# Weight rounding, ordering and busy products rearranged in a fused attention and feed-forward kernel

### What is the reference?

```python
# x: (32, 64, 256), ctx_768: (32, 256, 192), 16 heads of 64
x = x + xattn(layernorm(x), ctx_768)
x = x + attn(layernorm(x))
x = x + ffn(layernorm(x))

# xattn: every weight has a rank 32 correction (the "factors")
q = x @ Wq + x @ q_down @ q_up * (q_alpha / 32)      # k, v and the output likewise
out = softmax(q k^T / 8) v over 252 context rows
out = out + softmax(q k_ipa^T / 8) v_ipa over 4 rows # 16 heads each
return out @ Wo + bo + out @ o_down @ o_up * (o_alpha / 32)

# attn: causal, with a relative term from R = X @ Wr + br and b_nd
# ffn: block rounding along K, 32 elements share an exponent, 3 mantissa bits
h = gelu(round(x) @ round(w_fc)^T + b_fc)
return round(h) @ round(w_proj)^T + b_proj
```

### Which lines change?

VectorE's weight units and sums, which stood in steps 2 to 7, stand in steps 2 to 9, mostly behind the copy of the head outputs; the transposes move from steps 8, 8, 10, 12 to 6, 8, 10, 12, and the hidden bias from step 8 to 14. GpSimd's context split and its four weight subtractions wait for given counts of normalisations. The four output factor products stand together in step 4, in other banks. At the start 5 busy products instead of 18 stand ahead of the first factor products and 10 instead of 6 behind them; the first rounding difference of the key weights stands between the two merges. The later key merges stand ahead of the first maxima. SyncE stores and loads the hidden bias rows later.

```diff
@@ -231,7 +231,7 @@
         k_bank, v_bank, s_bank, pt_bank, pv_bank, turn = bank[0], bank[1], bank[2:4], bank[4], bank[5], bank[6:8]
         s_view = [a[:].rearrange("p (b j) -> p b j", b=TB) for a in s_bank]
         wo_bank = [bank[7], bank[1]]
-        lora_bank = dict(zip(MERGES, (bank[n] for n in (0, 1, 2, 3, 4, 5, 4, 5, 6, 7, 6, 7, 7, 6, 7, 6))))
+        lora_bank = dict(zip(MERGES, (bank[n] for n in (0, 1, 2, 3, 4, 5, 4, 5, 6, 7, 6, 7, 0, 1, 6, 7))))
         ipa_bank = [bank[2], bank[7]]
 
         t6, t7 = turn
@@ -349,8 +349,6 @@
             for w, key in ((b_wr, "b_Wr"), (b_wq, "b_Wq"), (b_wk, "b_Wk"), (b_wv, "b_Wv")):
                 sp.dma_start(w[:], d[key]).then_inc(S["ld_b"], 16)
 
-            sp.wait_ge(S["fc_part"], 3)
-            sp.dma_start(fcrow_dram.rearrange("n k p -> k n p"), fc_part[:]).then_inc(S["fcrow_stored"], 16)
             image_values(3)
 
             sp.wait_ge(S["nd_zero"], 2)
@@ -358,14 +356,17 @@
                 for h in range(RB):
                     row = q * RH + h * NB
                     sp.dma_start(b_nd[q][row:row + NB, h, :], d["b_nd"]).then_inc(S["ld_nd"], 16)
+            sp.wait_ge(S["v_full"], STEPS)
+            sp.dma_start(b_wp[:], d["b_Wproj"]).then_inc(S["ld_wp"], 16)
+            sp.wait_ge(S["fc_part"], 3)
+            sp.dma_start(fcrow_dram.rearrange("n k p -> k n p"), fc_part[:]).then_inc(S["fcrow_stored"], 16)
+
+            sp.wait_ge(S["wt_done"], 4)
+            skew(0)
             sp.wait_ge(S["fcrow_stored"], 16)
             sp.wait_ge(S["fcrow_zero"], 1)
             for n in range(3):
                 sp.dma_start(fcrow[32 * n:32 * n + 1, :], fcrow_dram[n:n + 1].rearrange("n k p -> n (k p)")).then_inc(S["fcrow_done"], 16)
-
-            sp.wait_ge(S["v_full"], STEPS)
-            sp.dma_start(b_wp[:], d["b_Wproj"]).then_inc(S["ld_wp"], 16)
-            skew(0)
             skew(1)
             sp.wait_ge(S["y_done"], 1)
             sp.dma_start(out[0:P, :], yo[0][:]).then_inc(S["stored"], 16)
@@ -386,6 +387,8 @@
 
                 low = slice(CR, P)
                 pool.wait_ge(S["ctx_hi_ready"], 2 * t + 2)
+
+                wait(pool, S["p_norm"], 2 * t)
                 pool.tensor_tensor(ctx_lo[t][:], ctx_raw[:, 0, :], ctx_hi[t][:].bitcast(F32), ALU.subtract).then_inc(S["ctx_lo_ready"], 1)
 
                 pool.wait_ge(S["ctx_lo_ready"], t + 1)
@@ -413,6 +416,8 @@
 
                 a, cols, part = weight_piece(f)
                 pool.wait_ge(S["wq_sum"], f + 1)
+
+                pool.wait_ge(S["p_norm"], (4, 6, 10, 12)[f])
                 pool.tensor_tensor(w_q[:, a, cols].rearrange("p (n k) -> p n k", k=BLK), w_raw[:, a, cols].rearrange("p (n k) -> p n k", k=BLK),
                                    w_unit[:, a, part].unsqueeze(2).to_broadcast([P, W_BLOCKS // 2, BLK]), ALU.subtract).then_inc(S["wq_done"], 1)
 
@@ -445,10 +450,8 @@
                     values_low()
                 if i == 3:
                     split_ctx(1)
-                if i in (7, 8):
-                    finish_weights(i - 7)
-                if i in (10, 11):
-                    finish_weights(i - 8)
+                if i in (7, 9, 13, 15):
+                    finish_weights((7, 9, 13, 15).index(i))
 
             stage_b_zeros()
             inverse_root(3, slice(1, 2))
@@ -745,10 +748,10 @@
                     part, src = w[:, j // 2, j % 2], lora_bank[key, j][:]
                 dve.scalar_tensor_tensor(part, src, alpha[:, a:a + 1], part, ALU.mult, ALU.add).then_inc(S["lora_merged"], 1)
 
-            def keys_low(h):
+            def keys_low(h, parts=range(2)):
 
                 cols = slice(h * HALF, (h + 1) * HALF)
-                for k in range(2):
+                for k in parts:
                     dve.wait_ge(S["wk_hi_ready"], 2 * h + k + 1)
                     dve.tensor_tensor(wk_lo[:, k, cols], a_wk[:, h, k], wk_hi[:, k, cols].bitcast(F32), ALU.subtract).then_inc(S["wk_split"], 1)
 
@@ -955,8 +958,9 @@
             scale_alpha()
             ctx_high(0)
             merge("k", 0)
+            keys_low(0, [0])
             merge("k", 1)
-            keys_low(0)
+            keys_low(0, [1])
             first_norm()
             merge("q", 0)
             merge("q", 1)
@@ -966,9 +970,9 @@
             values_low()
             merge("v", 2)
             merge("v", 3)
-            maxima(0)
             merge("k", 2)
             merge("k", 3)
+            maxima(0)
             maxima(1)
             norm(0)
             keys_low(1)
@@ -976,9 +980,6 @@
             for i in range(STEPS):
                 if i:
                     norm(i)
-                if i == 8:
-                    hidden_bias()
-                    lifting_identities()
                 if i == 9:
                     add_bias("a", 0)
                     add_bias("a", 1)
@@ -986,51 +987,51 @@
                     a_residual(0)
                     b_input(0)
                 if i == 13:
+                    r_copy(0)
                     bq_copy(0, 0)
                 if i == 15:
                     bq_copy(0, 1)
                 if i % 2 and i < STEPS - 1:
                     maxima(i + 1)
                     maxima(i + 2)
+                if i % 2 == 0 and i:
+                    head_outputs(i // 2 - 1)
                 if i == 0:
                     merge("q", 2)
                     merge("q", 3)
                     ctx_high(1)
                 if i == 2:
                     weight_units(0)
+                    weight_sums(0)
+                    weight_units(1)
                 if i == 3:
-                    weight_sums(0)
+                    weight_sums(1)
                 if i == 4:
-                    weight_units(1)
-                if i == 5:
-                    weight_sums(1)
-                    weight_units(2)
-                if i == 6:
-                    weight_sums(2)
-                    weight_units(3)
-                if i == 7:
-                    weight_sums(3)
-                if i == 12:
-                    add_bias("b", 0)
-                if i % 2 == 0 and i:
-                    head_outputs(i // 2 - 1)
-                if i == 3:
                     merge("o", 0)
                     merge("o", 1)
-                if i == 4:
+                if i == 5:
                     merge("o", 2)
                     merge("o", 3)
+                if i == 6:
+                    weight_units(2)
+                    weight_transposes(0)
+                if i == 7:
+                    weight_sums(2)
                 if i == 8:
-                    weight_transposes(0)
+                    weight_units(3)
                     weight_transposes(1)
+                if i == 9:
+                    weight_sums(3)
                 if i == 10:
                     weight_transposes(2)
                 if i == 11:
                     bxnT_copy(0)
                 if i == 12:
                     weight_transposes(3)
-                if i == 13:
-                    r_copy(0)
+                    add_bias("b", 0)
+                if i == 14:
+                    hidden_bias()
+                    lifting_identities()
 
             head_outputs(STEPS // 2 - 1)
             a_residual(1)
@@ -1066,8 +1067,8 @@
 
             lora_bank_free = {("v", 2): ("lora_merged", nth("v", 0)), ("v", 3): ("lora_merged", nth("v", 1)),
                               ("k", 2): ("q_done", 1),
-                              ("q", 2): ("lora_merged", nth("k", 2)), ("q", 3): ("lora_merged", nth("k", 3)), ("o", 0): ("ipa_done", 4), ("o", 1): ("q_done", 2),
-                              ("o", 2): ("lora_merged", nth("o", 0)), ("o", 3): ("lora_merged", nth("o", 1))}
+                              ("q", 2): ("lora_merged", nth("k", 2)), ("q", 3): ("lora_merged", nth("k", 3)), ("o", 0): ("k_done", 8), ("o", 1): ("v_done", 9),
+                              ("o", 2): ("q_done", 2), ("o", 3): ("ipa_done", 4)}
 
             def lora_product(key, j):
 
@@ -1140,6 +1141,9 @@
                     pe.wait_ge(S["ctx_split"], t + 1)
 
                 wait(pe, S["k_done"], i - 1 if i < G else i)
+                if i == 8:
+
+                    pe.wait_ge(S["lora_merged"], nth("o", 0))
                 cols = slice(h * P, (h + 1) * P)
                 parts = ((wk_hi[:, 0, cols], ctx_hi[t]), (wk_hi[:, 0, cols], ctx_lo[t]), (wk_lo[:, 0, cols], ctx_hi[t]),
                          (wk_hi[:, 1, cols], ctx_re[t]), (wk_lo[:, 1, cols], ctx_re[t]))
@@ -1163,6 +1167,9 @@
                     pe.wait_ge(S["k_done"], j + 3)
                 else:
                     pe.wait_ge(S["v_done"], j - 1 if j <= G + 1 else j)
+                if j == 9:
+
+                    pe.wait_ge(S["lora_merged"], nth("o", 1))
                 at, cols = slice(tile * P, (tile + 1) * P), half_of(n)
                 parts = ((ctx_hi[t], wv_hi[:, 0, cols]), (ctx_hi[t], wv_lo[:, 0, cols]), (ctx_lo[t], wv_hi[:, 0, cols]),
```

(13 more changed lines are left out.)

### Where does the old version spend its time?

The page is one execution under the profiler, slowest core; times in us unless marked ns, Lnnn a source line. Parts: engine busy times, 40 slices in busy tenths (PEclk is TensorE's granted clock), DMA queues, the critical chain, the costliest instruction groups (busy, mean ns, idle before and its releaser), DMA issues.

```text
span 159.8 us, 3578 instructions; the slowest of 8 cores (157.9 to 159.8 us)
## 1 busy us (share of the span) xinstructions
PE 149.6 (94%) x1386; PEld 107.6 (67%) x1386; DVE 105.5 (66%) x285; ACT 73.6 (46%) x185; POOL 26.5 (17%) x42
## 2 busy tenths in 40 slices
PE   4999999995999999995999989999999999999993
PEld 1334855463576779764789767979937986588492
DVE  0247733889709959999998586562425795981882
ACT  3021554750944726619328375165022354536561
POOL 3141000606010401445200000000070004010100
PEclk9999999999999999999999999999999999999999
DMA  3999999999600007994000025003220350000001
GB/s 86 205 262 277 181 260 260 212 340 287 274 10 0 0 8 172 267 314 205 5 8 6 0 33 234 0 0 133 63 71 4 131 131 4 4 2 2 4 0 66
DMA packets 5318, 18.06 MB, mean 113 GB/s; under 512 B 1227, under 2 KB 1619, under 8 KB 4214
## 3 DMA queue, kind: packets, MB, share of 16 engines
q1 hardware_dynamic: 5302, 17.83, 40.0%
HBM read 16.45 MB, written 1.32 MB: 111 GB/s over the span
## 4 chain that ended last, share of the span: by engine, by line
PE 43%; DVE 19%; DMA 14%; issue 11%; SPq 7%; ACT 3%; POOL 0%; POOLq 0%; DVEq 0%; ACTq 0%
DMA ctx_raw<-in_ctxT 14%; PE bank L1151 6%; PE bank L1222 5%; PE bank L1230 4%; PE bank L1174 4%; PE bank L1290 3%; DVE pr L781 3%; PE bank L1203 3%; PE bank L1317 2%; PE bank L1130 2%; SPq L275 2%; SPq L278 2%; PE bank L1190 2%; DVE negmax L766 2%; DVE w_amax L806 1%
## 5 line engine op out<-in xcount | busy, mean ns | idle before, releaser
L513 ACT ACTIVATE pT<-bank 128x512 f32<-128x512 f32 x16 | 9.6, 601 | 12.9 <-PE bank L1203 12.9
L507 ACT ACTIVATE pr<-bank,negmax 128x252 f32<-128x252 f32 x32 | 14.7, 472 | 0.0
L781 DVE TENSOR_SCALAR pr<-pr,rinv 128x252 f32<-128x252 f32 x32 | 13.4, 460 | 0.6
L491 ACT ACTIVATE v<-bank 128x512 f32<-128x512 f32 (+1 forms) x16 | 9.6, 598 | 8.1 <-PE bank L1174 4.2
L482 ACT ACTIVATE kT<-bank 128x504 f32<-128x504 f32 x16 | 9.6, 598 | 6.6 <-PE bank L1151 6.6
L788 DVE COPY oT<-bank 128x256 f32<-128x256 f32 x8 | 3.4, 423 | 13.3 <-PE bank L1222 13.3
L1203 PE MATMUL bank<-ident,pr 128*128 128x128 f32 x64 | 10.2, 281 | 2.0 <-DVE pr L782 1.9
L432 POOL TENSOR_TENSOR rstd<-var,minus_half 128x1 f32<-128x1 f32 (+1 forms) x4 | 2.5, 618 | 55.2 <-DVE var L676 41.9
L1203 PEld LDWEIGHTS bank<-ident,pr 128*128 128x128 f32 x64 | 7.1, 140 | 6.2 <-DVE pr L782 2.8
L505 ACT ACTIVATE pr<-shift 128x8 f32<-128x8 f32 x16 | 3.4, 215 | 17.0 <-DVE shift L768 17.0
L416 POOL TENSOR_TENSOR w_q<-w_raw,w_unit 128x1024 bf16<-128x1024 f32 x4 | 7.7, 1920 | 21.2 <-DVE w_raw L834 21.2
(11 more groups left out here) (163 smaller groups left out, 350.5 us busy)
## 6 DMA issues: line engine op xcount, KB each, us to landing
w_ipa<-in_W_ipa SPq DMA_DIRECT2D x2, 768.0 KB, 19.1
ctx_raw<-in_ctxT SPq DMA_DIRECT2D x2, 514.0 KB, 14.1
a_wq<-in_Wq SPq DMA_DIRECT2D x2, 512.0 KB, 15.1
a_wv<-in_Wv SPq DMA_DIRECT2D x2, 512.0 KB, 14.6
a_wo<-in_Wo SPq DMA_DIRECT2D x1, 1024.0 KB, 12.0
w_raw<-in_w_fc SPq DMA_DIRECT2D x1, 1024.0 KB, 8.6
w_raw<-in_w_proj SPq DMA_DIRECT2D x1, 1024.0 KB, 10.7
b_wq<-in_b_Wq SPq DMA_DIRECT2D x1, 1024.0 KB, 8.1
```

The source lines that it names most:

```text
L491: act.activation(v[j // G % 2][0:m, j % G, :], value_bank(j)[0:m, :], ACT.Copy).then_inc(S["v_done"], 1)
L507: m = act.activation(pr[q][:, b, 0:ORG], s_view[q][:, b, 0:ORG], ACT.Exp, bias=negmax[q][:, 0, b:b + 1], accum_out=sums[q][:, 0, b:b + 1])
L781: dve.tensor_scalar(pr[q][:, b, 0:ORG], pr[q][:, b, 0:ORG], rinv[q][:, 0, b:b + 1], None, ALU.mult)
```

### How long did it take before?

| what | value |
|---|---|
| median of 3 runs | 162.09 us (161.56 to 162.64) |
| the profiled execution's own time | 162.13 us |
| span of its slowest core | 159.8 us (cores: 157.9 to 159.8) |
| TensorE busy | 149.6 us (94%) |
| VectorE busy | 105.5 us (66%) |
| ScalarE busy | 73.6 us (46%) |
| GpSimd busy | 26.5 us (17%) |
| one normalisation, L781, mean of one (two a step) | 460 ns |
| one maximum, L766, mean | 671 ns |
| one exponential, L507, mean (two a step, with two reads of the sum) | 472 ns |
| one key copy, L482, mean | 598 ns |
| GpSimd's weight subtraction, L416, mean (four) | 1920 ns |

### Did it help?

Change in run time: +5.3%.

| | before | after |
|---|---|---|
| median | 161.82 us (161.48 to 162.64, 4 runs) | 170.35 us (169.56 to 171.87, 4 runs) |
| profiled execution: span of the slowest core | 159.8 us | 169.8 us |
| spans of all cores | 157.9 to 159.8 us | 165.1 to 169.8 us |
| mean granted TensorE clock of a core | 1.000 on all eight | 0.958 to 0.980 |
| TensorE busy, slowest core | 149.6 us (94%) | 151.9 us (89%) |

The ratio of after to before is 1.053, 95% interval [1.044, 1.062]. VectorE has no more work than before; the time is lost around it. Some executions of any kernel on all 8 cores are slower as a whole, at a lower clock on some cores; the medians, ranges and ratios here leave those out.

What follows compares the result with a forecast made beforehand. It took TensorE to bound the kernel where the change acts. Terms -1.0 + 2.6 + 1.05 + 0.1 gave +2.75 us, taken as 2.3 for slack: 164.4 us, range 161.2 to 166.2.

Steps and rivals of the forecast that it cites:

- the main mechanism: At step 2, weight work after the head output and before normalisation 3 delays the chain to key product 7, costing 2.6 us.
- slack that might absorb some: Over the whole sum: small slacks may absorb some of +2.75 us, so 2.3 us was taken.
- The delay in step 2: Value product to key product 7: 4.2 us of weight work before a 3.6 us chain, 5.4 becoming about 8.0 us.
- The moved factor product: The factor product of 1.07 us moves from the step 2 stretch to step 4, on TensorE: plus 1.05 us.
- TensorE's rate behind its waits: Behind TensorE's waits: the prediction gave no term for a lower clock, only for waits and added work.
- the later steps: Later even steps: 1.7 us wait at key product 11 stays; near the end 0.4 saved, 0.5 lost; +0.1 us in all.
- The start: At the start: second key merge waits for ScalarE's copy and the rounding difference, 0.65 us each; TensorE late by 0.95 us.
- GpSimd's subtraction: At one normalisation, stretched to 2.54 us: the new wait removes TensorE's 1.95 us wait, netting 1.0 us with the late start.

### Why was the prediction wrong?

It forecast a slower kernel, 164.4 us in a range of 161.2 to 166.2, and the kernel took 170.35 us. The direction and the main mechanism were right, the size was not: of 8.5 us it had 2.3. Its terms summed to 2.75 us, of which 0.45 was taken off for slack that might absorb some; no run showed such slack.

**The main cause.** In each even step VectorE's list has a copy of the head outputs, which must wait for TensorE's value product. The change put the feed-forward weight work behind that copy and ahead of the next normalisation. VectorE then idles ahead of the copy (6.32 us in step 2) and works off 4.4 us of weight rounding just when TensorE needs the normalisation, the maxima and, through the exponentials, the key copy. With that one statement moved behind the weight work and all else of the change kept, the kernel took 158.56 us instead of 170.35 (ratio to the kernel before 0.979 [0.973, 0.986]). The step 2 placement put alone into the kernel before made it slower by the ratio 1.028 [1.020, 1.036].

**The delay in step 2: right.** The prediction put 4.2 us of weight work ahead of a chain of 3.6 us (normalisation, maxima, exponentials, key copy), and so 2.6 us more between the value product of step 2 and key product 7. The median core shows 9.42 us against 6.53, 2.9 us more.

**The moved factor product: right.** The change makes all four output factor products in step 4, and 1.05 us more was forecast there. With the clock held up by busy products the stage from key product 7 to the next scores took 5.78 us against 4.65, 1.1 us more.

**The step that failed: TensorE's rate behind its waits.** The sum gave no term to the clock: it took every product behind a wait at the length that it had before. Behind the waits of 1.99 and 1.71 us in steps 3 and 4, and again behind key product 11's wait, the key and value products took 0.63 us instead of 0.40, the granted clock being at the lower of its two levels, 1.2 GHz and not 2.4. On the median core this cost 1.8 us in the first place (7.60 against 5.78 us) and 1.45 us in the second (3.95 against 2.50). With busy products put into those waits, which changed no start ahead of them, the clock stayed full and the kernel took 166.61 us, 3.7 us less. That is the largest missing term. The trace of before could have warned only in part: there TensorE waited 1.95 us at one place and 1.70 us at another, 34 us apart, and stayed at the full clock behind both. The Trainium skill, "TensorE: Matmul & The Clock Gate", section "What's actually happening", says that the array's clock is gated down to 1.2 GHz by how busy TensorE has lately been. The trace agrees on the two levels (0.63 and 0.40 us a product) and on the fall behind idle time.

**A term that was mis-sized: the later steps.** They were given 0.1 us in all: the wait at key product 11 stays, the earlier coefficient copy saves 0.4 and the hidden bias costs 0.5. The wait did stay, but the median core lost 0.7 us ahead of it (on the slowest core waits of 0.18 and 0.30 us are seen there), 0.35 us on the way to key product 15 (four cores lost 0.7 us there and four nothing) and 0.65 us behind that, 1.7 us together. With the head copy moved in step 2 only, the ratio to the kernel before was 1.008 [1.004, 1.013]; with it moved everywhere, 0.979. So the later placements are worth 4.7 us against the better order. The kernel before very likely paid part of that already, as it has weight transposes behind the copy in three later steps.

**The start: the sign was right, with little weight.** A loss of 0.95 us was forecast. The median core began its first queries 0.8 us later than before. The start as before, put back alone, gave 169.83 us, 0.5 less than 170.35, and put back together with the moved copy 157.44 us, 1.1 less than 158.56. On the slowest core of the profiled execution TensorE ran out of busy products, waited 3.1 us for the context and ran the start at half clock, so that its first queries came 3.9 us later than on the same core before; six of the other seven cores were at most 1.1 us later, or earlier.

**GpSimd's subtraction: right.** The change holds GpSimd's split of the context back so that it doesn't run beside a normalisation. That normalisation took 0.61 us instead of 2.54, and TensorE's wait behind it is gone (1.95 us on the slowest core before, 1.43 on the others). On the median core the value product of step 2 came 0.7 us earlier than before (44.36 against 45.09 us), where 1.0 was forecast.

**The sum by the median core**, in us: -0.7 up to the first value product, +2.9 by the delay, +1.1 by the factor product, +1.8 and +1.45 by the clock, +1.7 in the later steps: +8.25, against 8.5 measured on the whole. With the copy moved, the start as before and the rest of the change kept, the kernel took 157.44 us, a ratio of 0.973 [0.965, 0.980] to the kernel before. Of the 4.0 us that its median core gained, 1.5 stand ahead of the first value product, where GpSimd's new wait and the earlier key merges act; how the rest divides between the change and the moved copy was not separated.

### What carries over to other kernels?

Filler work for an engine that works its list in order belongs ahead of an instruction that waits for another engine, so that it fills the wait; behind it, the same work delays all that follows. Count for each such place the idle time ahead of the waiting instruction and the slack behind it. And where a change opens new waits on TensorE, price the products behind them at half clock too: here that was 3.3 of 8.5 us. It belongs in the range rather than in the middle, since the shorter waits cost it on some cores and not on others.

### What did the runs show of the hardware?

On all eight cores the clock fell around two waits of 1.99 and 1.71 us with 0.66 us of transposes between them, while single waits of 1.95 and 1.70 us left it full in the kernel before. The second wait isn't always needed: on core 0 the granted clock was 0.72 from 51 to 52 us and 0.50 from 52 us on, and its transposes, right behind the first wait, already took 1.10 us.

```profile
51.39 1.10 PE L1210 MATMUL bank<-ident,pr 128*128 128x128 f32 x4 [1.99 <-DVE pr L785]
```

Shorter waits gave either outcome. With the step 2 placement alone put into the kernel before, waits of 0.7 and 1.7 us brought the clock down on four of eight cores. Waits of 0.3 and 1.7 us near step 8 brought it down on six of eight cores in the kernel after, and on two of eight with only step 2 mended. What decides it was not settled.

GpSimd's subtractions hold up VectorE's instructions with two operands in SBUF (the on-chip memory of the tiles) as well, not only the normalisation. Timeline of the kernel after, VectorE and GpSimd:

```profile
55.92 1.75 DVE L837 TENSOR_TENSOR w_raw<-w_raw,w_unit 128x1024 f32<-128x1024 f32 x1
...
89.94 2.47 DVE L798 TENSOR_TENSOR first<-first,biases 128x256 f32<-128x256 f32 x2
...
54.67 1.91 POOL L421 TENSOR_TENSOR w_q<-w_raw,w_unit 128x1024 bf16<-128x1024 f32 x1 [7.36 <-DVE pr L785]
...
90.16 1.96 POOL L421 TENSOR_TENSOR w_q<-w_raw,w_unit 128x1024 bf16<-128x1024 f32 x1 [14.50 <-DVE pr L785]
```

The sum took 1.75 us where it takes 1.21 alone, and the two bias additions 2.47 us where they took 0.75 before. The additions end 0.3 us behind GpSimd's instruction (92.41 and 92.12 us), the sum 1.1 us behind it (57.67 and 56.58 us), which fits work that begins only when GpSimd is done. The maxima that run beside the subtractions kept their 0.67 us. The Trainium skill, "SBUF — State Buffer", section "Who interferes with whom", says that VectorE and GpSimd share a port pair that one of them holds for a whole instruction, that a VectorE instruction with two SBUF inputs contends for it, and that a reduction on this chip doesn't. The trace agrees with all three. So timing GpSimd to the maxima is sound, but it moved the collision in step 9 onto the bias additions.
